# The hyperbolic layer's chain moved into the block of the last aggregation, with bias rows on ScalarE

### What is the reference?

```python
def _L2_gnn_ref(x, adj, weight, bias):       # x: the layer-normed, rectified input h
    h = proj(mobius_matvec(weight, x, C_IN), C_IN)
    hyp_bias = proj(expmap0(bias[None, :], C_IN), C_IN)
    h = proj(mobius_add(h, hyp_bias, C_IN), C_IN)
    x_tangent = logmap0(h, C_IN)
    support_t = adj @ x_tangent
    h = proj(expmap0(support_t, C_IN), C_IN)
    xt = jax.nn.relu(logmap0(h, C_IN))
    return proj(expmap0(xt, C_OUT), C_OUT)
...
    h = jnp.maximum(_layernorm(x, axis=-1), 0.0)
    x = x + _L1_gnn_ref(h, adj, ...)         # the scan
    h = jnp.maximum(_layernorm(x, axis=-1), 0.0)
    x = x + _L2_gnn_ref(h, adj, L2_gnn_weight, L2_gnn_bias)
```

### What does the change do?

`hyperbolic_chain` no longer opens a block; it returns four parts that `hyperbolic_layer` (the former `aggregate_compact`) calls ahead of its loops, and TensorE waits for the halves group by group. The bias rows go from GpSimd to ScalarE, one activation per tile. The squared norm of the bias is made in the first stage of the kernel. Two preloads name the activation table. In the last body of the scan stage, the ninth block's transpose, sums and product move from behind the body into its steps 13, 14 and 15, with ScalarE's part at units 29 and 31.

```diff
-def aggregate_compact(nc, m, out, tag):
+def hyperbolic_chain(nc, ctx, m, a):
...
         give(act.activation(S("lm"), norm[:, OF_X], ACT.Ln, scale=-1.0, bias=1.0), 6)
+        act.preload_act_table_set("exp_and_others")
         act.wait_ge(for_act, 4)
         give(act.activation(th[:, :], arg[:, :], ACT.Tanh), 7)
+        act.preload_act_table_set("natural_log_exp_and_others")
         act.wait_ge(for_act, 5)
...
+        def bias_rows(g):
+            for t in range(g * GT, (g + 1) * GT):
+                last = act.activation(bias_part[:, t, :], bias[:, :], ACT.Copy, scale=s["c2"][:, t:t + 1])
+            last.then_inc(bias_part_ready, 1)
+
+        def high_half(g):
+            at = slice(g * GT, (g + 1) * GT)
+            act.wait_ge(sum_step, 2 * g + 2)
+            act.activation(m.hh[:, at, 0:D], m.agg[:, at, :], ACT.Copy).then_inc(high_ready, 1)
+
+        act.wait_ge(bias_in, 16)
+        act.wait_ge(c_ready, 1)
+        bias_rows(0)
+        for g in range(1, T // GT):
+            bias_rows(g)
+            high_half(g - 1)
+        high_half(T // GT - 1)
...
         hand(dve.tensor_scalar(S("var"), m.h_mv[:, :, 1], LN_EPS, None, ALU.add), 1)
-            dve.wait_ge(bias_in, 16)
-            tt(b_sq[:, :], bias[:, :], bias[:, :], ALU.mult)
-            link(dve.reduce_sum(norm2[:, OF_B], b_sq[:, :], axis=AX.X))
+        link(dve.tensor_copy(norm2[:, OF_B], m.bias_sq[:, :]))
...
-            tt(S("c2"), S("c2"), S("at_h"), ALU.mult)
+        dve.tensor_tensor(S("c2"), S("c2"), S("at_h"), ALU.mult).then_inc(c_ready, 1)
         dve.tensor_tensor(S("c1"), S("c1"), S("at_h"), ALU.mult).then_inc(c_ready, 1)
-            dve.wait_ge(c_ready, 1)
+        dve.wait_ge(c_ready, 2)
...
+    return on_sync, on_scalar, on_vector, halves_ready
...
+def hyperbolic_layer(nc, m, a, out, tag):
...
+            chain_on_sync(sp)
             with sp.Fori(0, NB) as ib:
...
                         for j in range(QT):
+                            if (k * QT + j) % GT == 0:
+                                pe.wait_ge(halves_ready, (k * QT + j) // GT + 1)
                             for it in range(BT):
...
+            chain_on_scalar(act)
             with act.Fori(0, NB // 2) as pair:
...
+            chain_on_vector(dve)
             with dve.Fori(0, NB // 2) as pair:
...
-        @block.gpsimd
-        def _(pool):
-            pool.wait_ge(c_ready, 1)
-            for g in range(T // GT):
-                at = slice(g * GT, (g + 1) * GT)
-                pool.tensor_tensor(bias_part[:, at, :], bias_on(GT), s["c2"][:, at].unsqueeze(2).to_broadcast([P, GT, D]),
-                                   ALU.mult).then_inc(bias_part_ready, 1)
...
+        act.activation(m.hh[:, 0, 0:D], self.w_bias[:, :], ACT.Square, accum_out=m.bias_sq[:, :]).then_inc(self.bias_squared, 1)
...
             def take_g_t(p):
                 act.wait_ge(misc_full, hyper_use(p, GT_) + 1)
+                if p:
+                    act.wait_ge(mx_squared, p)
...
-                        if u == 30:
+                        if u == (30 if front else 28):
                             square_mx(c - 2)
+                    if fused and not front:
+                        if u == 29:
+                            take_g_t(NB - 2)
+                        if u == 31:
+                            take_sums(NB - 2)
...
                     if fused:
-                        take_g_t(NB - 2)
-                        take_sums(NB - 2)
                         take_mx(NB - 2)
                         square_mx(NB - 2)
...
-                if fused and not front:
-                    transpose_g(NB - 2)
-                    sums_of_g(NB - 2)
-                    times_w(NB - 2)
+                    if fused and not front:
+                        if n == 13:
+                            transpose_g(NB - 2)
+                        if n == 14:
+                            sums_of_g(NB - 2)
+                        if n == 15:
+                            times_w(NB - 2)
...
-    hyperbolic_chain(nc, m, a)
-    aggregate_compact(nc, m, out, "l2")
+    hyperbolic_layer(nc, m, a, out, "l2")
```

More of the change, by code:

```diff
@@ L72, in __init__ @@
         self.h_sums = sb("h_sums", [P, NB, 2, BT], FP32)
+        self.bias_sq = sb("bias_sq_sum", [P, 1], FP32)
         self.mx_sq = sb("mx_sq_sum", [P, T], FP32)
@@ L97, in _ @@
         def _(act):
-            weights.on_scalar(act)
+            weights.on_scalar(act, m)
         @block.gpsimd
@@ L367, in _, with on_sync, on_scalar, give @@
                 pool.wait_ge(bits_out[k], 16 * (NB * NCH // RING + 1))
-def aggregate_compact(nc, m, out, tag):
+def hyperbolic_chain(nc, ctx, m, a):
+    sem = lambda name: ctx.enter_context(nc.semaphore(f"hc_{name}"))
+    sb = lambda name, shape: ctx.enter_context(nc.sbuf_tensor(f"hc_{name}", shape, FP32))
+    names = ("var", "rstd", "inv_var", "x_lnv", "x_y0", "x_tmp", "dot", "at_x", "at_h", "lp", "lm", "sq", "poly", "mask", "alpha", "x2", "xy",
+             "num_a", "num_b", "den", "c1", "c2", "hn2", "cross", "h_y0", "h_tmp", "rs_h", "n_h")
+    s = {n: sb(n, [P, T]) for n in names}
+    norm2, lnv, y0, tmp, rs, norm = (sb(n, [P, 2 * T + 1]) for n in ("norm2", "lnv", "y0", "tmp", "rs", "norm"))
+    OF_X, OF_M, OF_B = slice(0, T), slice(T, 2 * T), slice(2 * T, 2 * T + 1)
+    arg, th = sb("arg", [P, T + 1]), sb("th", [P, T + 1])
+    beta, y2 = sb("beta", [P, 1]), sb("y2", [P, 1])
+    mx, bias_part = sb("mx", [P, T, D]), sb("bias_part", [P, T, D])
+    bias = sb("bias", [P, D])
+    bias_in, mx_in, step, for_act, for_dve = sem("bias_in"), sem("mx_in"), sem("step"), sem("for_act"), sem("for_dve")
+    c_ready, bias_part_ready, sum_step, high_ready, halves_ready = (
+        sem("c_ready"), sem("bias_part_ready"), sem("sum_step"), sem("high_ready"), sem("halves_ready"))
+    S = lambda n: s[n][:, :]
+    by_block = lambda ap: ap.rearrange("p (b t) -> p b t", t=BT)
+    GB = GT // BT
+    def on_sync(sp):
+        sp.dma_start(bias[:, :], a["L2_gnn_bias"]).then_inc(bias_in, 16)
+        for g in range(T // GT):
+            sp.dma_start(mx[:, g * GT:(g + 1) * GT, :].rearrange("p (b t) d -> p b (t d)", t=BT),
+                         m.mx_rows[g * GB:(g + 1) * GB, :, :].rearrange("b p n -> p b n")).then_inc(mx_in, 16)
+    def on_scalar(act):
+        def give(ins, n):
+            ins.then_inc(for_dve, 1)
+            act.wait_ge(for_dve, n)
+        act.wait_ge(for_act, 1)
+        give(act.activation(S("x_lnv"), S("var"), ACT.Ln), 1)
+        give(act.activation(S("x_y0"), S("x_lnv"), ACT.Exp, scale=-0.5), 2)
+        act.wait_ge(for_act, 2)
+        give(act.activation(lnv[:, :], norm2[:, :], ACT.Ln, scale=ROOT_SCALE), 3)
+        give(act.activation(y0[:, :], lnv[:, :], ACT.Exp, scale=-0.5), 4)
+        act.wait_ge(for_act, 3)
+        give(act.activation(S("lp"), norm[:, OF_X], ACT.Ln, bias=1.0), 5)
+        give(act.activation(S("lm"), norm[:, OF_X], ACT.Ln, scale=-1.0, bias=1.0), 6)
+        act.preload_act_table_set("exp_and_others")
+        act.wait_ge(for_act, 4)
+        give(act.activation(th[:, :], arg[:, :], ACT.Tanh), 7)
+        act.preload_act_table_set("natural_log_exp_and_others")
+        act.wait_ge(for_act, 5)
+        give(act.activation(S("lp"), S("hn2"), ACT.Ln, scale=ROOT_SCALE), 8)
+        give(act.activation(S("h_y0"), S("lp"), ACT.Exp, scale=-0.5), 9)
+        act.wait_ge(for_act, 6)
+        give(act.activation(S("lp"), S("n_h"), ACT.Ln, bias=1.0), 10)
+        give(act.activation(S("lm"), S("n_h"), ACT.Ln, scale=-1.0, bias=1.0), 11)
+        def bias_rows(g):
[13 more added lines that the diff above has]
+        high_half(T // GT - 1)
+    def on_vector(dve):
+        link = chain(dve, step)
+        def tt(out, x, y, op):
+            link(dve.tensor_tensor(out, x, y, op))
+        def ts(out, x, s1, op0, s2=None, op1=ALU.bypass):
+            link(dve.tensor_scalar(out, x, s1, s2, op0, op1) if s2 is not None else dve.tensor_scalar(out, x, s1, None, op0))
+        def stt(out, x, scalar, y, op0, op1):
+            link(dve.scalar_tensor_tensor(out=out, in0=x, scalar=scalar, in1=y, op0=op0, op1=op1))
+        def hand(ins, n):
+            ins.then_inc(for_act, 1)
+            dve.wait_ge(for_act, n)
+        def artanh(n, out):
+            tt(out, S("lp"), S("lm"), ALU.subtract)
+            tt(S("sq"), n, n, ALU.mult)
+            ts(S("poly"), S("sq"), 1 / 15, ALU.mult)
+            for k in (13, 11, 9, 7, 5, 3):
+                stt(S("poly"), S("poly"), 1 / k, S("sq"), ALU.add, ALU.mult)
+            stt(S("poly"), S("poly"), 1.0, n, ALU.add, ALU.mult)
+            stt(S("poly"), out, -0.5, S("poly"), ALU.mult, ALU.add)
+            stt(S("poly"), n, 0.25, S("poly"), ALU.is_lt, ALU.mult)
+            stt(out, out, 0.5, S("poly"), ALU.mult, ALU.add)
+        hand(dve.tensor_scalar(S("var"), m.h_mv[:, :, 1], LN_EPS, None, ALU.add), 1)
+        link(dve.tensor_copy(norm2[:, OF_B], m.bias_sq[:, :]))
+        dve.wait_ge(for_dve, 2)
```

(180 more changed lines are left out.)

### What does the profiler show before the change?

The page is one execution under the profiler, slowest core; times in us unless marked ns, Lnnn a source line. Parts: engine busy times, 40 slices in busy tenths (PEclk is TensorE's granted clock), DMA queues, the critical chain, the costliest instruction groups (busy, mean ns, idle before and its releaser), DMA issues. The chain is left out here.

```text
span 1453.4 us, 21457 instructions
## 1 busy us (share of the span) xinstructions
PE 1096.5 (75%) x7015; PEld 731.3 (50%) x7064; DVE 1079.1 (74%) x1470; ACT 781.5 (54%) x1356; POOL 642.4 (44%) x378
## 2 busy tenths in 40 slices
PE   0366777767677388999999999999976650399995
PEld 0133443433344134566666666666555640388884
DVE  6688898888889606999898999989898906422223
ACT  3745455555544435766777767777676512133333
POOL 4011011111110108998898989889898602100000
PEclk9989988998999699999999999999988755699997
DMA  8388988888886216425244252432322001355551
GB/s 259 137 319 308 360 308 317 318 313 317 310 325 224 94 56 226 140 87 191 100 149 137 98 191 106 150 126 91 116 91 83 26 23 67 103 164 161 162 165 42
DMA packets 66243, 252.84 MB, mean 174 GB/s; under 512 B 8328, under 2 KB 9104, under 8 KB 53200
## 3 DMA queue, kind: packets, MB, share of 16 engines
q1 hardware_dynamic: 48896, 220.55, 45.0%
q10 hardware_dynamic: 17280, 31.46, 5.7%
HBM read 219.88 MB, written 32.11 MB: 173 GB/s over the span
## 5 line engine op out<-in xcount | busy, mean ns | idle before, releaser
L1118 DVE TENSOR_TENSOR_SCAN agg<-ps,state_fast,bx_fast 128x512 f32<-128x512 f32 x320 | 391.4, 1266 | 72.9 <-POOL bx_fast L830 36.7
L830 POOL TENSOR_TENSOR bx_fast<-dtu_fast,bbc_fast 128x1024 f32<-128x1024 f32 x160 | 373.8, 2365 | 25.3 <-DVE agg L1118 12.5
L1053 ACT ACTIVATE ps<-dts_fast,decay_fast 128x512 f32<-128x512 f32 x320 | 218.0, 686 | 104.7 <-DVE agg L1118 97.0
L261 ACT ACTIVATE sign_out<-adj 128x2048 bf16<-128x2048 uint32 x100 | 191.0, 1910 | 152.5 <-DVE bits L285 152.3
L294 DVE TENSOR_TENSOR masked<-bits,ps 128x1024 bf16<-128x1024 fp8e4 x200 | 235.7, 1218 | 26.1 <-DVE bits L285 21.4
L332 PE MATMUL ps<-h_halves,masked 128*128 128x257 f16 x1600 | 233.9, 294 | 11.0 <-DVE masked L294 10.2
L458 PE MATMUL ps<-h_halves,bits_l 128*128 128x257 f16 x1600 | 177.8, 274 | 65.5 <-DMA bits_l<-adj_compact 65.5
L1296 PE MATMUL ps<-bits_fast,h_halves 128*128 128x512 fp8e4 x800 | 194.4, 386 | 24.6 <-DVE h_halves L163 24.1
L320 PE MATMUL ps<-y_block,yt 16*128 16x512 bf16 x400 | 82.7, 418 | 164.8 <-DVE masked L294 90.4
L458 PEld LDWEIGHTS ps<-h_halves,bits_l 128*128 128x128 fp8e4 x1600 | 156.4, 98 | 87.0 <-issue 65.8
L332 PEld LDWEIGHTS ps<-h_halves,masked 128*128 128x128 bf16 x1600 | 148.9, 103 | 87.8 <-issue 42.0
(11 more groups left out here) (264 smaller groups left out, 1206.7 us busy)
## 6 DMA issues: line engine op xcount, KB each, us to landing
adj<-in_adj SPq DMA_DIRECT2D x100, 1024.0 KB, 5.9
bbc_fast<-b_rows SPq DMA_DIRECT2D x80, 512.0 KB, 4.6
adj_compact<-bits ACTq DMA_DIRECT2D x100, 256.0 KB, 5.2
bits_fast<-adj_compact SPq DMA_DIRECT2D x40, 640.0 KB, 4.4
bits_l<-adj_compact SPq DMA_DIRECT2D x40, 640.0 KB, 4.1
cbc_fast<-b_rows SPq DMA_DIRECT2D x40, 256.0 KB, 4.3
x_cur<-in_x SPq DMA_DIRECT2D x1, 2560.0 KB, 9.6
h_block<-in_L_gnn_h SPq DMA_DIRECT2D x10, 256.0 KB, 5.3
```

What stands on the lines that cost most here:

```text
L261: act.activation(junk[:, k % 2, :], adj[:, k % RING, :].bitcast(U32), ACT.Sign, accum_out=m.nz[:, bass.ds(ib * NCH + k, 1)]).then_inc(coun ...
L830: pool.tensor_tensor(bx[:, n % LAG, :, :], dtu[:, :, :], bbc[:, n // 2 % 4, n % 2, :].unsqueeze(1).to_broadcast([P, 2, W]), ALU.mult).then ...
L1053: act.activation(da[u % 3], dts[:, q, h, :], ACT.Exp, scale=decay[:, h * ST + n:h * ST + n + 1]).then_inc(a_ready, 1)
L1118: dve.tensor_tensor_scan(hs[:, n % LAG, h, :], da[u % 3], bx[:, n % LAG, h, :], state[:, u:u + 1], ALU.mult, ALU.add).then_inc(scan_done, 1)
```

### What were the times without the change?

| what | value |
|---|---|
| median of three runs | 1456.92 us |
| profiled execution, its time | 1455.45 us |
| profiled execution, its span | 1453.4 us |
| TensorE busy over the span | 1096.5 us (75%) |
| L458, matmuls of the last aggregation | 1600, 177.8 us busy |
| GpSimd products for the bias rows, L1698 | 5, 13.3 us busy |
| TensorE busy from 1196 to 1227 us | 0 us of 31 |
| TensorE busy from 1227 to 1254 us | 0 us of 27 |
| TensorE busy from 1290 to 1440 us | 146.28 us of 150, granted clock 1.00 |

### What happened to the run time?

The edit saved 2.6% of the run time.

The changed kernel takes 1417.80 us (median of four runs, 1417.36 to 1422.00), against 1457.04 us for the kernel before in the same session: 39.2 us less, a ratio of 0.9738 with a 95% interval of 0.9719 to 0.9756. The profiled execution after took 1418.05 us, with a span of 1415.9 us against 1453.4. The spans differ by 37.5 us and the medians by 39.2, because the profiled execution before, at 1455.45 us, was 1.6 us faster than its kernel's median.

What follows compares the result with a forecast made beforehand. One dependent chain from the last scan to the last aggregation's first matmul was taken to set the end; scan's end 4, short operations 7.3 and wide operations 23 us sum to 34 us saved, predicting 1422.5 us, range 1414 to 1431.

Steps and rivals of the forecast that it cites:

- the wide operations: Between the chain and TensorE's first matmul of the last aggregation: starting on group one alone, without barrier or bits load, gives 24 us.
- fifty added waits on TensorE: In the last aggregation, waiting group by group costs TensorE 1 us, taken from the 24 us.
- some 7 us: Group one's bias rows, add, high half and low half, all that TensorE needs before starting, take some 7 us.
- The chain of short operations: Short operations before the wide ones: bias load's 2.38 us and table loads' 5.1 us go; less one small copy, 7.3 us.
- all four table loads: In the short operations: four loads of 1.28 us each move into ScalarE's idle time, 5.1 us.
- The scan's end: Last add waits 7.7 us behind the ninth block's work; spreading that over steps 13 to 15 gives 4 us.
- The 4 us themselves: At the scan's end, 4 of 7.7 us counted: waits go, but the ninth block's TensorE work still precedes the last add.
- The way to slower: Last aggregation: piecemeal start keeps TensorE at 148 ns per matmul, not 111; all 1600 cost 59 us more; slower 0.03.

### Why was the prediction right?

The main cause of the 39.2 us, with 18.0 of them, is that TensorE now starts the last aggregation on the first group of tangent vectors instead of after all five, a barrier and a load of bits; three smaller parts give about 7 us each: the bias rows off GpSimd, the ninth block's work moved into the last body, and the table preloads with the bias norm. With the chain put back into a block of its own and all else of the change kept, the kernel took 1436.36 us instead of 1417.80: against the kernel before in the same session, 18.0 of the 39.2 us were gone. That run's trace shows 17.0 us: the first matmul comes 24.36 us after the last coefficient instead of 7.37. Of these 17.0 us, 5.2 are the barrier and the load, and the rest, 11.7, is the wait for groups two to five (the changed kernel's first matmul is at 1220.38, and the last group's second fp16 half is done at 1232.12).

Point by point:

- The prediction gave the wide operations 24 us, less 1 us for fifty added waits on TensorE; the two traces show 24.13 us between the last coefficient and the first matmul (31.50 against 7.37), and 0.56 us more from there to the end. The forecast of "some 7 us" to the first group was 7.37, and TensorE did not starve: a group came every 3.53 us, and the first 32 matmuls took some 5.6 us, at a granted clock of 0.60. The 24.13 us split without remainder: 17.0 for the common block, and 7.1 for taking the bias rows off GpSimd. With the rows put back there alone, a VectorE add again took 2.80 us beside GpSimd and 1.23 without it, and the kernel took 1425.06 us. The Trainium skill says of this, on the page "SBUF — State Buffer", section "Who interferes with whom", that a VectorE instruction with two SBUF inputs contends with a GpSimd instruction that reads SBUF; the trace agrees, by these 2.80 against 1.23 us.
- The chain of short operations was forecast 7.3 us shorter and became 7.78 us shorter (30.48 to 22.70). The prediction moved all four table loads into idle time; two are left there, and the other two are not needed any more. Each table load cost what its row showed, 1.28 us: with the preloads out and the bias norm back in the chain, the four loads returned, the chain took 29.48 us, and the kernel 1425.70 us. The page "ScalarE: Activation LUTs" of the Trainium skill, section "Table sets: the hidden batching unit", lists one set that holds both the logarithm and the exponential. The trace agrees: with that set preloaded, the logarithm at 1206.58 and the exponential at 1206.84 ran with no load between them, where without the preload each was given one of its own.
- The scan's end was the term of the sum that was sized too small. The prediction took 4 of the 7.7 us by which the last add was late; the two traces show 6.15 us (4.63 to the gate, 1.52 from there to the chain), and with the ninth block's work put back behind the last body the kernel took 1425.61 us, which makes the move worth 7.2 us. What was left out is TensorE's pace, which the prediction took to be the same on both sides: the last add took 1.04 instead of 1.91 us and the 16 output matmuls 2.02 instead of 3.75, 2.6 us together. From 1163 to 1168 us the granted clock was 0.96 after, against 0.67 before from 1163.0 to 1170.6.
- The 4 us themselves, for which the prediction gave no working, came near the net of the wait. It shrank by 7.36 us (7.70 to 0.34), but the last product came 3.62 us later: 3.7 us net. Of the 3.62 us, 0.77 were there ahead of the stretch (GpSimd's last product of the scan at 1150.28 against 1149.51), about 1.2 arose on ScalarE and about 1.6 on TensorE. On TensorE the sums now stand ahead of the matmul that the product needs, behind 16 matmuls that took 3.42 us at the lower clock (0.50). On ScalarE the change also takes the norm of the eighth block's product two units earlier (unit 28 instead of 30), ahead of a ScalarE operation that a scan waits for: 1.10 us in the changed kernel, 0.51 to 1.29 us in all four profiles with this order, nothing in the two without. So part of the gain was given back there; no run put that norm back alone.
- The way to slower that it named, TensorE kept at 148 ns per matmul by a start in pieces, did not come. TensorE waited for no group after the first, the granted clock was 0.81 in the first 11.7 us and 1.00 from 1240.4 on, and from ScalarE's first reading of the first block's sums to that of the tenth's it took 157.36 us in both kernels (1241.75 to 1399.11, and 1278.96 to 1436.32 before). So the waits in blocks two to ten cost nothing that these traces show. The first block took 0.85 us longer up to that reading, with a granted clock of 0.89 in the first 20 us against 0.93 before.

What the four parts are worth, each taken out alone, adds up to the whole: 18.0 + 6.7 + 7.2 + 7.3 = 39.2 us. That it does so to the tenth is luck, as each is uncertain by about 3 us; the traces give 17.0 + 7.1 + 6.15 + 7.78 less 0.56, which is 37.5 us. They lie one behind the other on a single dependent path, and no run shows one hiding another.

Not settled is what decides the pace of the 16 output matmuls. They took 3.75 us in both profiles with the ninth block's work behind the last body, and 2.02 us in three of the four profiles with it ahead, but 3.76 us in the fourth, that with the table loads and the bias norm put back. The granted clock was 0.50 (1.2 GHz) under them where they were slow and 1.00 (2.4 GHz) where they were fast; in the fourth profile it fell at 1172.4 us, 2.2 us ahead of them, and in the changed kernel's at 1177.0, behind them. Why it fell sooner there is open. So the 1.7 us that they gave in the changed kernel's profile go with the move most times, not each time.

### What carries over to other kernels?

Where a stage is made in groups and the next one reads it in the same order, ask what the first group alone needs: waiting per group, and loading the next stage's data meanwhile, gave 17 us here, more than all that was saved inside the stage. On a chain of dependent short operations every visible wait and table load counts in full, so its rows can be added up. For TensorE work that moves, take its price from rows at both levels of the clock (1.06 and 2.08 us for the same eight matmuls here), and let the range of the forecast hold both. Before ScalarE's work is moved ahead, look for who waits for the operation that it passes.

### What was not expected of the hardware?

The same eight-matmul product of 128x128 tiles took 2.08 us behind the last body, in both profiles with that order, and 1.06 us inside it, in all four. Before, the granted clock under it was 0.50 (1.2 GHz, from 1165.75 to 1172.25 us); after, it was 1.00 (2.4 GHz, from 1163.5 to 1177.0).

The fall did not come in a wait: before, TensorE stood idle from 1163.31 to 1165.27 us with the clock at 1.00, which fell at about 1165.6, after TensorE had gone back to work. Nor did the clock merely stay up in the changed kernel. It was 0.50 there from 1160.25 to 1163.25 us, where 16 matmuls behind a wait of 2.99 us took 3.42 us, against 1.91 us at 1.00 with the ninth block's work put back behind the last body; it rose at about 1163.4, behind that work, in which TensorE had no break. The slow stretch thus came ahead of the last pieces instead of under them, and the move gave back more than the net of the waits.

GpSimd and VectorE held each other up. The five bias-row products took 2.87 to 2.94 us each but for one of 1.89 us, and while that one ran, the VectorE add beside it took 2.83 us instead of 1.23. No run shows such a product with VectorE idle throughout, so what it takes alone is not known.
